# The selective scan on tiles of two states by 64 channels, its loads moved, and the roots of two norms on ScalarE

**Trace summary.** One profiled execution on the slowest core, in us unless ns is written; L12 is line 12 of the kernel. 1 busy time (PEld: TensorE's weight loads), 2 busy tenths in 40 slices (PEclk: granted clock), 3 DMA queues, 4 the chain that ended last, 5 costly groups with the idle time before them and its releaser, 6 DMA issues. The chain is left out here.

```text
span 3675.3 us, 72261 instructions
## 1 busy us (share of the span) xinstructions
PE 3191.6 (87%) x20682; PEld 1978.1 (54%) x20682; DVE 2633.9 (72%) x3823; ACT 1891.7 (51%) x3788; POOL 2156.6 (59%) x1311
## 2 busy tenths in 40 slices
PE   8968948888888888888888675999798975999999
PEld 4446624444454455544455464666576864555555
DVE  2457749999999999999999576444453346665665
ACT  2237756666666666666666453444343443444443
POOL 2238869999999999999999343222211122222222
PEclk9979968999999999999999885999898985999999
DMA  2224555666666656666665331011100123333332
GB/s 85 78 104 194 219 194 167 190 190 189 189 185 190 190 188 190 185 191 187 190 190 164 102 94 42 24 26 26 29 26 24 45 53 70 70 73 72 71 76 55
DMA packets 276307, 443.47 MB, mean 121 GB/s; under 512 B 124026, under 2 KB 208380, under 8 KB 268028
## 3 DMA queue, kind: packets, MB, share of 16 engines
q1 hardware_dynamic: 276220, 442.39, 40.2%
HBM read 358.46 MB, written 79.74 MB: 119 GB/s over the span
## 5 line engine op out<-in xcount | busy, mean ns | idle before, releaser
L1173 POOL TENSOR_TENSOR scan.part<-scan.state,scan.bc 128x992 f32<-128x992 f32 x512 | 1156.3, 2293 | 56.4 <-DVE scan.state L1122 29.3
L929 PE MATMUL scan.y_ps<-scan.part,keep.ident 128*128 128x496 f32 x2048 | 984.1, 620 | 67.1 <-POOL scan.part L1173 66.7
L1025 ACT ACTIVATE scan.decay_ps<-scan.ins,scan.a_neg 128x494 f32<-128x494 f32 x768 | 513.1, 673 | 451.1 <-DVE scan.state L1122 451.0
L929 PEld LDWEIGHTS scan.y_ps<-scan.part,keep.ident 128*128 128x128 f32 x2048 | 386.6, 202 | 552.7 <-issue 343.5
L1122 DVE TENSOR_TENSOR_SCAN scan.state<-scan.decay_ps,scan.drive 128x496 f32<-128x496 f32 x576 | 645.7, 1165 | 9.0 <-ACT scan.decay_ps L1025 9.0
L2608 POOL TENSOR_TENSOR moe2.accT<-moe2.accT,moe2.wy 128x256 f32<-128x256 f32 x217 | 157.6, 726 | 441.4 <-DVE moe2.wy L2575 441.4
L2532 ACT ACTIVATE moe2.hid<-moe2.hid_ps,moe2.b 128x256 f32<-128x256 f32 x496 | 208.3, 471 | 341.2 <-PE moe2.hid_ps L2481 341.2
L2564 DVE TENSOR_SCALAR moe2.hid<-moe2.hid_ps,moe2.b 128x256 f32<-128x256 f32 x496 | 217.2, 479 | 189.7 <-PE moe2.hid_ps L2481 189.7
L1100 DVE TENSOR_TENSOR scan.drive<-scan.dtu_ps,scan.bc 128x992 f32<-128x992 f32 x288 | 335.2, 1164 | 7.7 <-ACT scan.dtu_ps L1010 7.6
L974 PEld LDWEIGHTS scan.shared_ps<-scan.diag,scan.dtuT 124*128 124x128 f32 x2048 | 250.5, 193 | 80.6 <-issue 79.0
L2481 PE MATMUL moe2.hid_ps<-moe2.now,moe2.w 64*128 64x256 f32 x1984 | 283.8, 405 | 5.5 <-ACT moe2.now L2545 5.5
(11 more groups left out here) (288 smaller groups left out, 5091.2 us busy)
## 6 DMA issues: line engine op xcount, KB each, us to landing
scan.bc<-rates SPq DMA_DIRECT2D x384, 496.0 KB, 4.3
scan.ins<-spill SPq DMA_DIRECT2D x32, 1488.0 KB, 7.8
spill<-min.kept SPq DMA_DIRECT2D x32, 992.0 KB
scan.bc<-rates SPq DMA_DIRECT2D x128, 248.0 KB, 3.7
moe2.gates<-spread SPq DMA_DIRECT2D x62, 512.0 KB, 6.2
spill<-min.steps SPq DMA_DIRECT2D x32, 496.0 KB, 2.6
tok.xt<-xT SPq DMA_DIRECT2D x16, 512.0 KB, 4.4
min.x<-turned.normT SPq DMA_DIRECT2D x32, 124.0 KB, 2.1
```

What stands on the lines that cost most here:

```text
L929: last = pe.matmul(y_ps[:, k, 0:PAIR], ident[:, :], part[n % DEPTH][:, k, :], start=False, stop=(n == STATES - 1), skip_group_check=True)
L1025: act.activation((kept_decay if n in PE_DRIVES else decay)[k][:, :, 1:L], dt[:, :, 1:L], ACT.Exp, scale=a_neg[:, k, n:n + 1]).then_inc(dec ...
L1173: pool.tensor_tensor(part[n % DEPTH][:, :, :], state[n % DEPTH][:, :, :], over_tiles(bc[n % RING][:, 1, :], KH), ALU.mult).then_inc(parted, 1)
```

**Old kernel.**

| | before |
|---|---|
| time, median of 3 runs | 3676.91 us (3675.07 to 3682.07) |
| the profiled execution: time / span | 3677.11 us / 3675.3 us |
| TensorE busy | 3191.6 us (87%) |
| VectorE busy | 2633.9 us (72%) |
| GpSimd busy | 2156.6 us (59%) |
| ScalarE busy | 1891.7 us (51%) |
| bytes moved by DMA | 443.47 MB, mean 121 GB/s |
| stretch 1000 to 1500 us (scan): VectorE, GpSimd, TensorE, ScalarE busy | 492.41, 483.63, 441.78, 314.81 us |
| the same stretch: granted TensorE clock, DMA share | 0.94, 0.61 |

**Reference program.**

```python
A = -jnp.exp(A_log)                          # 256 channels x 16 states
def step(h, inp):
    dt_t, B_t, C_t, u_t = inp
    dA = jnp.exp(dt_t[..., None] * A)
    h = dA * h + (dt_t * u_t)[..., None] * B_t[:, None, :]
    y = jnp.einsum('bds,bs->bd', h, C_t)
    return (h, y)
_, ys = jax.lax.scan(step, h0, (T(dt), T(Bm), T(Cm), T(u)))
y = jnp.swapaxes(ys, 0, 1) + D_param * u
y = y * _silu(z)
return jnp.einsum('ble,de->bld', y, out_proj_w)
```

**Change tried.** A scan tile now holds two neighbouring states of 64 channels (a place), in place of one state of 128 channels; a pair still has 16 places of two scan instructions each. A tile of C (or B) holds two states, each on 64 partitions, and serves two places. dt and dt u are needed twice, once in each half of the partitions, and are copied there by DMA (`twice_dt`, `twice_dtu`). VectorE makes the drives of six places, GpSimd of two (6 and 14), TensorE of the eight odd ones; for VectorE's, ScalarE copies B (not dt u, as before) to PSUM. TensorE adds a part to y with a 128 by 64 matrix (`fold`) that sums the two states. The next pair's transposed B and its rows of u and dt are asked for as a pair begins, its gate row after the gating; u and dt are multiplied and turned in the middle of the pair. In `pre1` and `pre3` ScalarE takes the square root, VectorE the reciprocal, and GpSimd scales.

```diff
@@ scan @@
     DEPTH = 4
-    RING = 8
-    POOL_DRIVES = (5, 9, 13)
-    PE_DRIVES = (7, 10, 12, 15)
     BLOCKS = PAIR // HALF
+    PLACES = STATES
     LEAD = 4
     EARLY = 3
-    DVE_DRIVES = [n for n in range(STATES) if n not in POOL_DRIVES + PE_DRIVES]
+    ORDER = [m // 2 + (m % 2) * (STATES // 4) for m in range(STATES // 2)]
+    POOL_DRIVES = (6, 14)
+    PE_DRIVES = tuple(range(1, PLACES, 2))
+    DVE_DRIVES = [p for p in range(PLACES) if p not in POOL_DRIVES + PE_DRIVES]
     NDVE, NPOOL, NPE = len(DVE_DRIVES), len(POOL_DRIVES), len(PE_DRIVES)
-    LAST = DVE_DRIVES[-1]
-    BEHIND = {1: 7, 4: 10, 6: 12, 8: 15}
-    LAID_BEHIND = {0: 0, 1: 1, 7: 2, 10: 3}
+    COUPLES = NPE // 2
+    LAYS = 2 * BLOCKS
+    LAG = 5
+    FIRST_PE = STATES // 2
+    def couple(p):
+        return (p // 4) * 2 + p % 2
+    def half_of(p):
+        return p % 4 // 2
...
+        fold = sc.sb("fold", [P, D])
+        inner, steps, gates, dtu = ([sc.sb(f"{n}{s}", [P, KH, PAIR]) for s in slots] for n in ("inner", "steps", "gates",
+                                                                                              "dtu"))
+        twice_dt, twice_dtu = ([sc.sb(f"{n}{s}", [P, KH, 2, PAIR]) for s in slots] for n in ("twice_dt", "twice_dtu"))
...
-        dtu_ps = sc.ctx.enter_context(nc.psum_tensor("scan.dtu_ps", [P, KH, 512], F32))
+        drive_ps = sc.ctx.enter_context(nc.psum_tensor("scan.drive_ps", [P, 2, 512], F32))
+        b_ps, aux_ps = sc.bank("b_ps"), sc.bank("aux_ps")
+        dtuT = [sc.sb(f"dtuT{s}", [P, KH, BLOCKS, P]) for s in slots]
+        bT = [sc.sb(f"bT{s}", [P, BLOCKS, STATES - FIRST_PE]) for s in slots]
+        diag = [sc.sb(f"diag{w}", [P, 2, BLOCKS, HALF]) for w in range(COUPLES)]
...
                 def load(t, s):
-                    sp.dma_start(ins[s][:, :, :, :].rearrange("p x k c -> p (x k c)"),
-                                 spill[bass.ds(number(t, s), 1)].rearrange("a p x k c -> (a p) (x k c)")
-                                 ).then_inc(ins_in[s], 16)
+                    n = number(t, s)
+                    for tile, x in ((inner[s], U), (steps[s], DT)):
+                        load_row(t, s, tile, x, ins_in[s])
+                    for i in range(2):
+                        for j in quarters:
+                            sp.dma_start(twice_dt[s][lanes[i], :, j, :],
+                                         spill[bass.ds(n, 1), lanes[j], DT, :, :].rearrange("a p k c -> (a p) k c")
+                                         ).then_inc(twice_dt_in[s], 16)
                 def load_columns(t, s):
-                    for j, n in enumerate(PE_DRIVES):
-                        move_rows(sp, bT[s][:, j, :],
-                                  rates[bass.ds(number(t, s), 1), n, 0, :].rearrange("a (q t) -> t (a q)", t=HALF),
-                                  bT_in[s], allow_slow_non_contiguous=True)
-                def load_rates(t, s, n):
-                    if n in PE_DRIVES:
-                        sp.dma_start(bc[n % RING][:, 1, :],
-                                     rates[bass.ds(number(t, s), 1), n, 1, :].broadcast_to([P, PAIR])
-                                     ).then_inc(bc_in[n % RING], 16)
...
+                    for q in range(BLOCKS):
+                        move_rows(sp, bT[s][:, q, :],
+                                  rates[bass.ds(number(t, s), 1), FIRST_PE:, 0, q * HALF:(q + 1) * HALF]
+                                  .rearrange("a n t -> t (a n)"), bT_in[s], allow_slow_non_contiguous=True)
...
+                def spread_dtu(t, s):
+                    sp.wait_ge(dtu_ready, number(t, s) + 1)
                     sp.sem_inc(asked, 1)
...
+                    for i in range(2):
+                        for j in quarters:
+                            sp.dma_start(twice_dtu[s][lanes[i], :, j, :], dtu[s][lanes[j], :, :]
+                                         ).then_inc(twice_dtu_in[s], 16)
...
+                def load_rates(t, s, o):
+                    for i in range(2):
+                        n = 2 * ORDER[o] + i
+                        if o % 2:
+                            sp.dma_start(bc[o][lanes[i], 1, :],
+                                         rates[bass.ds(number(t, s), 1), n, 1, :].broadcast_to([D, PAIR])
+                                         ).then_inc(bc_in[o], 16)
+                        else:
+                            sp.dma_start(bc[o][lanes[i], :, :].rearrange("p x c -> p (x c)"),
+                                         rates[bass.ds(number(t, s), 1), n:n + 1].rearrange("a n x c -> (a n) (x c)")
+                                         .broadcast_to([D, 2 * PAIR])).then_inc(bc_in[o], 16)
+                def refill(t, s, o):
+                    sp.wait_ge(parted, counted(t, s, o // 2 * 4 + 2 + o % 2) + 1)
+                    sp.sem_inc(asked, 1)
+                    load_rates(*job_after(t, s), o)
...
                 def pair(t, s):
...
+                    final = is_job(t, s, PAIRS - 1)
                     if not is_job(t, s, 0):
+                        if not final:
+                            sp.wait_ge(laid, number(t, s) * COUPLES * LAYS)
+                            sp.sem_inc(asked, 1)
+                            sp.wait_ge(y_ready, number(t, s) * KH)
+                            sp.sem_inc(asked, 1)
+                            sp.wait_ge(decay_ready, number(t, s) * PLACES * 2)
+                            sp.sem_inc(asked, 1)
+                            load_columns(*job_after(t, s))
+                            load(*job_after(t, s))
                         sp.wait_ge(gated_ready, number(t, s))
                         sp.sem_inc(asked, 1)
...
+                        if not final:
+                            load_row(*job_after(t, s), gates[1 - s], SZ, gates_in[1 - s])
+                    if not final:
+                        for o in range(len(ORDER)):
+                            if o == 2:
+                                spread_dtu(*job_after(t, s))
+                                if not is_job(t, s, 0):
+                                    store(*job_before(t, s))
+                            refill(t, s, o)
+                    else:
                         store(*job_before(t, s))
@@ scan, TensorE @@
+                def add_up(t, s, p):
+                    pe.wait_ge(parted, counted(t, s, p) + 1)
+                    pe.sem_inc(seen, 1)
+                    for j in quarters:
+                        last = pe.matmul(y_ps[lanes[j], half_of(p), 0:PAIR], fold[:, :], part[p % DEPTH][:, j, :],
+                                         start=False, stop=(p in (PLACES - 3, PLACES - 1)), skip_group_check=True)
                     last.then_inc(summed, 1)
...
+                def make_drive(t, s, p):
+                    x = PE_DRIVES.index(p)
+                    w, k = x // 2, x % 2
+                    pe.wait_ge(laid, (number(t, s) * COUPLES + w + 1) * LAYS)
+                    if x == 0:
+                        pe.wait_ge(turned_kept, (number(t, s) + 1) * KH)
+                    for j in quarters:
+                        pe.wait_ge(scanned, scans(counted(t, s, p) - 2, j))
+                        pe.sem_inc(seen, 1)
+                        for q in range(BLOCKS):
+                            for i in range(2):
+                                last = pe.matmul(drive_ps[lanes[i], j, q * HALF:(q + 1) * HALF],
+                                                 dtuT[s][0:HALF, k, q, lanes[j]], diag[w][0:HALF, i, q, :], start=True,
+                                                 stop=True, skip_group_check=True)
+                        last.then_inc(pe_driven, 1)
...
                         project(*job_before(t, s))
+                    make_drive(t, s, LAG)
                     pe.wait_ge(y_ready, (number(t, s) + 1) * KH)
...
+                    for p in range(PLACES):
+                        if p and p + LAG in PE_DRIVES:
+                            make_drive(t, s, p + LAG)
+                        if p == PLACES - 3 and not final:
+                            make_drive(*job_after(t, s), 1)
+                        add_up(t, s, p)
+                        if p in (5, 8) and not final:
+                            turn(*job_after(t, s), p // 8)
+                    if not final:
+                        make_drive(*job_after(t, s), 3)
@@ scan, ScalarE @@
+                def keep_b(t, s, m):
+                    act.wait_ge(bc_in[2 * m], (number(t, s) + 1) * 32)
+                    before = sum(p < 4 * m for p in DVE_DRIVES)
+                    if m or not is_job(t, s, 0):
+                        act.wait_ge(driven, number(t, s) * NDVE + before)
+                    act.activation(b_ps[:, 0:PAIR], bc[2 * m][:, 0, :], ACT.Copy).then_inc(b_kept, 1)
...
+                def lay(t, s, w, at):
+                    act.wait_ge(bT_in[s], (t + 1) * MOVED * BLOCKS)
                     if not is_job(t, s, 0):
...
```

(102 more changed lines are left out.)

279 lines of the change are left out of this document (122 added, 157 removed).

**Outcome.** The kernel now needs 3.6% less time.

The changed kernel took 3546.71 us (median of 4 runs, 3545.99 to 3552.04), beside 3675.99 us for the kernel before: a ratio of 0.9643, with a 95% interval of 0.9627 to 0.9659. It is faster by 129 us, or 3.6%, about twice the gain that was forecast, and outside the range.

The account below looks back on a forecast made before the run. The prediction took VectorE and GpSimd as both full in the scan, with GpSimd setting the pair after the change. Scan 62 us, norms 15 us off, start-up 8 us back: 3677 - 62 - 15 + 8 = 3608 us, range 3575 to 3690.

Parts of the forecast that it names:

- Which engine sets the pair: In the scan, GpSimd would set the pair with 19 operations, 42.9 us, against VectorE's 39 operations, 42.3 us.
- The pair before: In the scan before the change, one pair of sequences takes 45.55 us from one gating multiply to the next.
- The waits in the new plan: In the changed scan, 0.7 us a pair allowed for waits at the gating and input turn, making 43.6 us.
- TensorE: In the scan, half-width products overlap: 0.062 us a drive pass, 0.24 a summing pass, about 35 us a pair.
- The rival by which it could have been slower: Scan loading order: transposed B ahead of rows stalls GpSimd 4 us a pair; kernel about 3710 us; slower given 0.18.
- Norms and start-up: Two gating norms: 1.74 to 1.5 us a chunk, 15 us gained; first scan pair: 8 us lost waiting for copied tiles.

**Why the prediction was wrong.**

The sum failed in two of its terms: the length of a pair before the change, taken as 45.55 us where it is 46.30 us on average, and the waits in the new plan, taken as 0.7 us a pair where GpSimd has none. The engine that sets the pair was right.

**The main cause of the gain.** The two full engines got less to do, GpSimd 19 operations a pair in place of 20 and VectorE 39 in place of 42, and at the same time GpSimd's waits inside the pair, 1.4 us before, went away. Without the second the first is worth almost nothing: in the old plan, with one drive left out on GpSimd and three on VectorE, the kernel ran only 8 us shorter, as GpSimd was then idle for 3.5 us a pair. In the new plan one drive moved from VectorE to GpSimd costs 74 us (3620.9 against 3546.7 us). Its pair of 45.02 us is still shorter than the 46.30 us of the kernel before, which has 20 operations on GpSimd too, but 42 on VectorE in place of 38. So of the 3.60 us a pair, 2.3 come with GpSimd's count once the plan is there, and about 1.3 with the plan and VectorE's lighter load together. No run parts these two. An estimate: VectorE's 42 operations at 1.085 us would hold the pair at 45.6 us by themselves.

**Which engine sets the pair: right.** The prediction said that GpSimd would, with 19 operations of 2.26 us. It does, without a gap: 42.77 us a pair. A drive moved from VectorE to GpSimd gave 3620.9 us, a drive moved from GpSimd to VectorE 3570.0 us. Both are worse, and both times follow from the counts within 3 us.

**The pair before: mis-sized.** "One pair of sequences takes 45.55 us" was read from a single pair of the trace. No pair but the last was shorter: it is one in which VectorE never waited. The 31 pairs average 46.30 us. This is 0.75 us a pair, 23 us of the gain, that the prediction had no place for. A total over the stretch would have shown it: GpSimd was busy for 483.63 us of 500 between 1000 and 1500 us, and VectorE for 492.41.

**The waits in the new plan: mis-sized.** The prediction allowed 0.7 us a pair for waits at the gating and the input turn, on top of 42.9 us of work. The trace has none on GpSimd, and the pair is 42.70 us on average where 43.6 was forecast: 28 us more gain, most of it these 0.7 us, the rest operations of 2.25 in place of 2.26 us. It took such waits to be a constant cost of the loop. In the old order TensorE waited 3.3 us for the turned input at each pair's start and then summed its backlog at full width, and GpSimd waited for it. In the old plan with the four drives left out, half-width sums alone took GpSimd's waits for TensorE from 50.8 to 19.2 us in 1235, and twice as many tiles for B and C took its waits for those from 28.4 us to none, while its waits for the input's load rose from 3.7 to 20.5 us. What removes the rest in the new plan, the earlier loads or the turning at mid-pair, stays open, as neither was tried by itself.

**TensorE: right.** The prediction said that products of 64 output partitions overlap, at 0.062 us a drive pass and 0.24 us a summing pass, 35 us a pair. The trace has 0.066 and 0.253 us, and TensorE busy for 394.7 us in 500, or 33.8 us a pair. The Trainium skill, TensorEngine Tiling (Array Packing), under Key Properties, says that different tiles of the array can run weight loads and matmuls in parallel. The trace agrees, with about half the busy time of a full-width pass in both groups. With the products ordered as four of the lower half and then four of the upper, passes of one half alone started 0.106 us apart, like full-width ones (0.112 us), and two ran in that time once the other half joined in, 0.45 us later. The kernel was no slower, at 3548.0 us, so the overlap does not hang on strict alternation.

**The rival by which it could have been slower: did not come.** The new order of loading puts the transposed B of the next pair ahead of its rows, and asking for it was to take perhaps 12 us, so that GpSimd would stall. SPq's timeline of the kernel after:

```profile
1197.31 4.14 SPq L200 DMA_DIRECT2D scan.bT<-rates  x8
1201.63 0.35 SPq L877 DMA_DIRECT2D scan.inner<-spill  x1
1202.17 0.35 SPq L877 DMA_DIRECT2D scan.steps<-spill  x1
```

Eight requests took 4.14 us, less than the 6.15 us of eight before, though they carry twice the elements. Before, they stood behind a load of 1488 KB, and now they are ahead of the loads; their shape changed too, and no run tells which of the two made them quicker. The rows were asked for by 1202.5 us, the first of them landed 3.7 us later by the median, and GpSimd took them at 1208.22 us without waiting.

**Norms and start-up: mis-sized, both small.** The norms were to give 15 us and gave 20 (1.74 to 1.41 us a chunk). The first pair of the scan was to cost 8 us more; the first gating starts at 598.0 us in both kernels, so it cost nothing.

The misses add up: 23 + 28 + 5 + 8 = 64 us, against a forecast gain of 69 us and 131.6 us in the two spans.

**What to carry to other kernels.**

Where two engines are nearly full, take the pair's length from the whole stretch, first to last over the count, and not from one pair: the distance between the average and the best pair is the cost of their waits on each other. An operation saved on a full engine counts only if the engines that free its buffers can follow. Before forecasting, look for the burst after each pair boundary: who holds the parts that the full engine will want, and how long does it need for them? And waits hide behind one another. In the old plan the summing, then the ring and then the input load came up one by one, and a change that moves all of them at once can give more than its count of operations says: 3.60 us a pair here, for one operation of 2.25 us fewer on GpSimd.

**What the runs showed of the hardware.**

**The clock can fall when TensorE gets less to do.** These are windows of the kernel before with four drives left out, sums of 64 output partitions and 16 tiles for B and C. The columns are the stretch, its length, the busy time and count of TensorE, its weight loads, VectorE, ScalarE and GpSimd, then the granted clock, DMA share and GB/s.

```profile
1203.00:1207.00 4.00, 2.10 (x8) 0.40 (x8) 3.07 (x3) 2.36 (x5) 4.00 (x3) 1.00 0.60 226
...
1211.00:1215.00 4.00, 3.36 (x10) 0.40 (x8) 4.00 (x5) 2.89 (x7) 4.00 (x3) 0.50 0.59 147
```

Between 1203 and 1208 us TensorE had only bursts of about 1.05 us, one every 2.25 us. The granted clock then went from 1.00 to 0.50, from 2.4 to 1.2 GHz, and the same four passes took 1.92 us. Over 1000 to 1500 us the mean was 0.82 in both old-plan runs with half-width sums, and 0.94 in the old plan with full-width sums. In the changed kernel, where the eight drives stand between the sums, it was 0.99, and 0.94 to 1.00 in its three variants. So part of what half-width sums could give in the old plan may have gone back to the clock; how much was not measured. The Trainium skill, TensorE: Matmul & The Clock Gate, under "What's actually happening", describes the gate as binary and released by activity; the two levels here agree with it.

**Products for the two halves of the output partitions need not take turns in the program.** With four products of one half ahead of four of the other, the second half's first pass started while three passes of the first half were still to start. And a sum into the lower half started ahead of drive passes of the upper half that stand before it in the program, in 203 of 231 places of the scan between 645 and 1880 us.
